# Attention scores in two-bank groups only, rounds written out, and the last turn's end in two halves

## The diff under test

All banks of a query tile are cut into pairs, so that a round has 68 groups. Since 68 is no multiple of 3 or 9, the slot and buffer of a group follow from its number over all rounds (`turn_of`), and the loops over rounds of TensorE, ScalarE and GpSimd are written out. In the last turn of the feed-forward network the products of the first two token tiles are made together, then those of the third and of the fourth; VectorE does the norm and the residual of the first pair, then of the second, and each pair is stored on its own.

```diff
+def turn_of(u, i, buffers):
+    return (u * NGR + i) % buffers
...
 def score_groups():
     groups = []
     for qt, banks in score_banks():
-        cuts = [1] + [2] * ((len(banks) - 2) // 2) + [1]
-        ...
-        for i, c in enumerate(cuts):
-            groups.append((qt, banks[at_:at_ + c], i == len(cuts) - 1))
-            at_ += c
+        for i in range(0, len(banks), 2):
+            groups.append((qt, banks[i:i + 2], i == len(banks) - 2))
...
         # gpsimd
-            mask(probs[i % NPB], ...).then_inc(masked, 1)
+            mask(probs[turn_of(u, i, NPB)], ...).then_inc(masked, 1)
-        with pool.Fori(0, END) as u:
+        for u in range(END):
...
         # scalar
-                nc.scalar.activation(probs[i % NPB][:, 0:n], p_s[i % NSB][:, 0:n],
+                nc.scalar.activation(probs[turn_of(u, i, NPB)][:, 0:n], p_s[turn_of(u, i, NSB)][:, 0:n],
                                      ACT.Exp).then_inc(probs_ready, 1)
-        with act.Fori(1, NU) as u:
+        for u in range(1, NU):
             body(u, False)
...
         # tensor: the same for p_s and probs in scores and values, and
-        peeled(pe, NU, body)
+        for u in range(NU):
+            body(u, u == 0, u == NU - 1)
...
-def ln_stats(nc, g, step, n, tile, var_ready):
+def ln_stats(nc, g, step, n, tile, var_ready, j0=0, j1=TG):     # and ln_apply: tiles j0 to j1
...
         # sync, after the last turn
-                    sp.wait_ge(ob_ready, NG)
-                    store(NG - 1)
+                    for b in range(2):
+                        pair = slice(2 * b, 2 * b + 2)
+                        sp.wait_ge(ob_ready, NG + b)
+                        sp.dma_start(ov[NG - 1, :, pair], ob[:, pair]).then_inc(out_done, 16)
...
         # tensor, the last product of a turn
-                            use(D, *[[... for p, c in order] for j in range(TG)])
+                            ends = [[... for p, c in order] for j in range(TG)]
+                            for together in (ends[:2], ends[2:3], ends[3:]) if last else (ends,):
+                                use(D, *together)
...
         # scalar, after the last turn
-                    tail(NG - 1)
+                    for b in range(2):
+                        pair = slice(2 * b, 2 * b + 2)
+                        act.wait_ge(var_f, NG + b)
+                        nc.scalar.activation(g.sd[:, 2, pair], g.mv[:, 2, pair, 1], ACT.Sqrt).then_inc(std_f, 1)
...
         # vector
+                def end_pair(step, b):
+                    j0, j1 = 2 * b, 2 * b + 2
+                    wait_apart(dve, passed, y_ready, at(NG - 1, TG, TG + j1))
+                    ln_stats(nc, g, step, 2, y_tile, var_f, j0, j1)
+                    dve.wait_ge(std_f, NG + b)
+                    ln_apply(nc, g, step, 2, y_tile, y_tile, j0, j1)
+                    step.join()
+                    dve.wait_ge(out_done, NG * 16)
+                    nc.vector.tensor_tensor(ob[:, j0:j1], y[:, j0:j1], x2[:, (NG - 1) % 2, j0:j1],
+                                            ALU.add).then_inc(ob_ready, 1)
...
+                        if last:
+                            step = Chain(dve, passed, step_f, at(it, LN_STEPS, 0))
+                        for b in range(2):
+                            for j in (2 * b, 2 * b + 1):
+                                put_y(j)
+                            if last:
+                                end_pair(step, b)
                     peeled(dve, NG, body)
-                    tail_end(NG - 1, tail_start(NG - 1))
```

More of the change, by code:

```diff
@@ L150, in score_groups @@
     for qt, banks in score_banks():
-        cuts = [1] + [2] * ((len(banks) - 2) // 2) + [1]
-        assert sum(cuts) == len(banks)
-        at_ = 0
-        for i, c in enumerate(cuts):
-            groups.append((qt, banks[at_:at_ + c], i == len(cuts) - 1))
-            at_ += c
+        assert len(banks) % 2 == 0
+        for i in range(0, len(banks), 2):
+            groups.append((qt, banks[i:i + 2], i == len(banks) - 2))
     return groups
@@ L173 @@
 LAG = 4
-assert NGR % NPB == 0 and NGR % NSB == 0
+assert NGR % 2 == 0
 HAS_TRI = [any(tri for _, tri in banks) for _, banks, _ in GROUPS]
@@ L1078, in put_mask @@
             wait_apart(pool, passed, probs_ready, at(u, NGR, i + 1 + NSB))
-            mask(probs[i % NPB], [tuple(tri) for _, tri in GROUPS[i][1]]).then_inc(masked, 1)
+            mask(probs[turn_of(u, i, NPB)], [tuple(tri) for _, tri in GROUPS[i][1]]).then_inc(masked, 1)
         MASKS = [i for i in range(NGR) if HAS_TRI[i]]
         pool.memset(g.ones[:], 1.0).then_inc(ones_ready, 1)
-        with pool.Fori(0, END) as u:
+        for u in range(END):
             for i in MASKS:
@@ L1121, in scores @@
                 rows = slice((h % 2) * PARTS, (h % 2 + 1) * PARTS)
-                ins = pe.matmul(p_s[i % NSB][:, n * QW + c:n * QW + c + w],
+                ins = pe.matmul(p_s[turn_of(u, i, NSB)][:, n * QW + c:n * QW + c + w],
                                 KT[rows, h // 2, kb * P:(kb + 1) * P],
@@ L1145, in values @@
                     ins = pe.matmul(p_o[order % 2][h * STRIP:(h + 1) * STRIP, q0:q0 + w],
-                                    V[:, kb, h, :], probs[i % NPB][:, n * QW + c:n * QW + c + w],
+                                    V[:, kb, h, :], probs[turn_of(u, i, NPB)][:, n * QW + c:n * QW + c + w],
                                     start=(kb == KPQ * qt), stop=(kb == (0 if qt else 3)),
@@ L1308, in split_xf, with ln_apply @@
     nc.vector.tensor_tensor(lo, bank_tokens(bank), hi.bitcast(F32), ALU.subtract).then_inc(ready, 1)
-def ln_stats(nc, g, step, n, tile, var_ready):
-    for j in range(TG):
+def ln_stats(nc, g, step, n, tile, var_ready, j0=0, j1=TG):
+    for j in range(j0, j1):
         step.add(nc.vector.bn_stats(g.st[:, n, j], tile(j)))
     step.join()
-    for j in range(TG):
+    for j in range(j0, j1):
         step.add(nc.vector.bn_aggr(g.mv[:, n, j], g.st[:, n, j]))
     step.join()
[L1319 to L1325, removed]
+    nc.vector.tensor_scalar(g.mv[:, n, j0:j1, 1], g.mv[:, n, j0:j1, 1], LN_EPS, None,
+                            ALU.add).then_inc(var_ready, 1)
+def ln_apply(nc, g, step, n, tile, out, j0=0, j1=TG):
+    step(nc.vector.reciprocal(g.rs[:, n, j0:j1], g.sd[:, n, j0:j1]))
+    for j in range(j0, j1):
         step.add(nc.vector.tensor_scalar(out(j), tile(j), g.mv[:, n, j, 0:1], g.rs[:, n, j:j + 1],
@@ L1513, in program @@
                     peeled(sp, NG, body)
-                    sp.wait_ge(ob_ready, NG)
-                    store(NG - 1)
-                    sp.wait_ge(out_done, (NG + 1) * 16)
+                    for b in range(2):
+                        pair = slice(2 * b, 2 * b + 2)
+                        sp.wait_ge(ob_ready, NG + b)
+                        sp.dma_start(ov[NG - 1, :, pair], ob[:, pair]).then_inc(out_done, 16)
+                    sp.wait_ge(out_done, (NG + 2) * 16)
                     sp.wait_ge(at_in, NG * 16)
@@ L1599, in body @@
                         if exact:
-                            use(D, *[[(ha_s[:, p, c, toks[j]], W3[:, c, :], 2 * (2 * HC + c) + p if j == 0 else None)
-                                      for p, c in order] for j in range(TG)])
+                            ends = [[(ha_s[:, p, c, toks[j]], W3[:, c, :], 2 * (2 * HC + c) + p if j == 0 else None)
+                                     for p, c in order] for j in range(TG)]
+                            for together in (ends[:2], ends[2:3], ends[3:]) if last else (ends,):
+                                use(D, *together)
                         else:
@@ L1741, in body, with put_y @@
                                                               bank_tokens(p_mix[b][:])).then_inc(xs_ready, 2)
-                        for j in range(TG):
+                        def put_y(j):
                             n = 4 * HC + j
```

## The computation

```python
x = x + _layernorm(attn(_layernorm(x)))        # causal softmax attention, RMS norm and rope on q and k
x = x + _layernorm(ffn(_layernorm(x)))

def ffn(x):                                    # ternary weights, a scale for each output
    h = silu(tlin(x, w1)) * tlin(x, w2)        # 256 -> 1024
    h = gelu(tlin(h, h1)); h = gelu(tlin(h, h2))   # 1024 -> 1024, exact gelu
    return tlin(h, w3)                         # 1024 -> 256
```

## Where the time went without the edit

| | |
|---|---|
| median of 3 runs (lowest, highest) | 1336.36 us (1336.24, 1336.67) |
| the profiled execution: time, span | 1336.11 us, 1334.4 us |
| TensorE busy | 1305.6 us, 98% of the span |
| VectorE, ScalarE, GpSimd busy | 753.9, 752.4, 193.5 us |
| first and last exponential start at | 125.1 and 642.7 us |
| two copies of the same query tile's sum in neighbouring rounds | 351.71 and 415.59 us, a round of 63.9 us |
| last 64 products (128x256), from about | 1313.3 to 1320.4 us |
| store of a turn, issue to landing, median | 2.9 us |

### Profiler output for the unedited kernel

How to read it: one execution, slowest core, us unless ns; L and a number is a source line. 1 busy time by engine, 2 the same in 40 slices (tenths; PEclk the granted TensorE clock), 3 DMA queues, 4 the chain that set the end, 5 groups by cost and what they waited for, 6 DMA issues and landing times.

```text
span 1334.4 us, 24595 instructions
## 1 busy us (share of the span) xinstructions
PE 1305.6 (98%) x7554; PEld 823.9 (62%) x7554; DVE 753.9 (56%) x1445; ACT 752.4 (56%) x1018; POOL 193.5 (15%) x368
## 2 busy tenths in 40 slices
PE   6998999999999999999999999999999999999996
PEld 3665333333333333333688888888888888888885
DVE  6996174737373744254772845738457375473733
ACT  4677999999999999999522313212222122222311
POOL 4666030303131212122000000000000000000000
PEclk9998999999999999999999999999999999999998
DMA  5579744445354445330110100101001000010000
GB/s 185 206 263 258 220 120 131 119 119 126 110 138 122 125 114 127 90 99 5 41 40 0 49 1 0 47 0 47 0 0 47 0 31 16 0 47 0 16 0 18
DMA packets 65882, 102.76 MB, mean 77 GB/s; under 512 B 13088, under 2 KB 27296, under 8 KB 64416
## 3 DMA queue, kind: packets, MB, share of 16 engines
q1 hardware_dynamic: 65824, 102.06, 26.4%
HBM read 68.45 MB, written 33.55 MB: 76 GB/s over the span
## 4 chain that ended last, share of the span: by engine, by line
PE 89%; DVE 4%; SPq 2%; issue 1%; DMA 1%; ACT 1%; POOL 0%; DVEq 0%; ACTq 0%; POOLq 0%
PE psum L1563 48%; PE psum L1145 23%; PE psum L1122 15%; PE psum L1279 2%; SPq L678 1%; SPq L418 1%; DMA qk_parts<-lo 1%; DVE ra L643 1%; DVE lo L565 1%; DVE ms L584 1%; DVE rb L645 1%; DVE g_stats L516 0%; DMA X<-x 0%; PE psum L1289 0%; DVE ri L590 0%
## 5 line engine op out<-in xcount | busy, mean ns | idle before, releaser
L1101 ACT ACTIVATE probs<-psum 128x1024 f32<-128x1024 f32 (+1 forms) x576 | 506.3, 1026 | 11.2 <-PE psum L1122 9.0
L1145 PE MATMUL psum<-probs,V 128*32 128x512 f32 (+3 forms) x2560 | 326.1, 541 | 0.0
L1122 PEld LDWEIGHTS psum<-QT,KT 64*128 64x128 f32 x1280 | 112.4, 186 | 238.5 <-ACT probs L1101 221.9
L1641 ACT ACTIVATE temp<-psum,S_scales 128x512 f32<-128x512 f32 x128 | 86.6, 688 | 275.9 <-PE psum L1563 272.7
L1563 PE MATMUL psum<-ha_s,Wr 128*128 128x512 f32 x1024 | 235.1, 391 | 0.0
L1563 PE MATMUL psum<-hb_s,Wr 128*128 128x512 f32 x1024 | 234.1, 390 | 0.0
L1122 PE MATMUL psum<-QT,KT 64*128 64x512 f32 (+3 forms) x1280 | 227.3, 423 | 3.4 <-ACTq L1094 1.7
L1563 PEld LDWEIGHTS psum<-ha_s,Wr 128*128 128x128 f32 x1024 | 192.2, 188 | 40.1
L1563 PEld LDWEIGHTS psum<-hb_s,Wr 128*128 128x128 f32 x1024 | 191.7, 188 | 39.5
L1071 POOL TENSOR_SCALAR_AFFINE_SELECT probs<-probs 128x256 f32<-128x256 f32 (+1 forms) x288 | 111.8, 408 | 377.5 <-ACT probs L1101 371.0
L1190 DVE COPY o_sb<-psum 128x512 f32<-128x512 f32 x32 | 22.0, 688 | 213.5 <-PE psum L1145 213.4
(11 more groups left out here) (95 smaller groups left out, 902.5 us busy)
## 6 DMA issues: line engine op xcount, KB each, us to landing
KT<-qk_parts SPq DMA_DIRECT2D x256, 64.0 KB, 2.3
QT<-qk_parts SPq DMA_DIRECT2D x256, 64.0 KB, 2.3
staged<-wffn SPq DMA_DIRECT2D x11, 1024.0 KB, 5.2
v_all<-vst SPq DMA_DIRECT2D x8, 1024.0 KB, 5.5
qk_parts<-hi SPq DMA_DIRECT2D x16, 512.0 KB, 5.3
qk_parts<-lo SPq DMA_DIRECT2D x16, 512.0 KB, 7.2
V<-v_all SPq DMA_DIRECT2D x32, 256.0 KB, 3.2
x_in<-x SPq DMA_DIRECT2D x9, 512.0 KB, 3.9
```

Source lines behind the costliest of these rows:

```text
L1101: nc.scalar.activation(probs[i % NPB][:, 0:n], p_s[i % NSB][:, 0:n], ACT.Exp).then_inc(probs_ready, 1)
L1122: ins = pe.matmul(p_s[i % NSB][:, n * QW + c:n * QW + c + w], KT[rows, h // 2, kb * P:(kb + 1) * P], QT[rows, h // 2, qt * QW + q0:qt * QW ...
L1145: ins = pe.matmul(p_o[order % 2][h * STRIP:(h + 1) * STRIP, q0:q0 + w], V[:, kb, h, :], probs[i % NPB][:, n * QW + c:n * QW + c + w], star ...
L1641: nc.scalar.activation(dst, bank[n % NBK][:], ACT.Gelu, scale=S[:, layer, m:m + 1]).then_inc(h23_ready, 1)
```

## Expected

The prediction took ScalarE's exponentials to set the pace in attention, with TensorE almost level. From 1336.4 us it took 10 us for attention and 2.8 us for the end, giving about 1323.5 us, between 1317 and 1330.

## Measured

The edit saved 1.3% of the run time.

The changed kernel takes 1319.29 us (median of 4 runs, 1317.7 to 1321.05) against 1336.3 us before: ratio 0.9874, 95% interval 0.9856 to 0.9892, 17.0 us faster. 1323.5 us was predicted, in a range of 1317 to 1330. The profiled execution of the changed kernel took 1317.71 us, with a span of 1316.0 us.

What follows compares the result with a forecast made beforehand.

Steps and rivals of the forecast that it cites:

- ScalarE sets the pace, not TensorE: In steady attention, ScalarE's exponentials were taken to bound the kernel, about 0.92 us per two-bank group, with TensorE almost level.
- Merging the one-bank groups: In attention, turning 64 one-bank activations into 32 two-bank ones was taken to save 10 us.
- the mean durations of the activations: For ScalarE in attention, 64 x 0.669 - 32 x 1.071 was to take away 8.5 us.
- the pace: In attention, 68 groups at 0.92 us were to give 62.4 us a round against 63.9, 12 us over eight rounds.
- Part of the idle time goes too: In attention, some ScalarE idling was to vanish as no step makes only two one-bank scores; no separate size given.
- Writing the rounds out costs nothing: Writing out the loops over rounds was expected to cost nothing.
- The split end saves 2.8 us: At the kernel's end, handling tiles in two pairs was to save 2.1 us plus perhaps 0.7 us, 2.8 us.
- VectorE's chain: At the end, the 7.2 us chain from last product to store was to shorten with two tiles, saving 2.1 us.
- the end after the last addition: At the kernel's end, the smaller last store was to save perhaps 0.7 us.
- The way to slower: At 32 query-tile changes, longer TensorE steps idle ScalarE half a microsecond: 16 us more, about 1340 us; slower had chance 0.05.

## Looking back

### Why the prediction was right

**The main cause.** The kernel got faster because ScalarE, which set the pace of most of attention, has 544 exponentials of two banks instead of 512 of two banks and 64 of one, and no longer waits for scores behind the ones of one bank: a round went from 63.9 to 62.35 us and attention from 520.4 to 506.7 us, 13.7 of the 17.0 us. Of the 1.55 us a round, some 0.3 us is ScalarE's own work and some 1.3 us exponentials that came late.

- *ScalarE sets the pace, not TensorE, which looks 98% busy.* Right for the steady stretches, and shown for the changed kernel: when an eighth of the columns was taken from the exponentials off the diagonal, and TensorE's longest chain of products in a step kept its length, a round went from 62.35 to 60.3 us and the kernel to 1300.7 us. In the kernel before this was read from the trace only, and behind the one-bank groups it was the other way round, as told below. TensorE's limit is close: its step fell from 1.83 to 1.66 us and no further, and ScalarE began to idle, 2.1 us a round, about 1.5 us of it where TensorE itself waited for loads.
- *Merging the one-bank groups is worth about 10 us in attention.* Right in kind, too small: 13.7 us. The forecast took 8.5 us from the mean durations of the activations (64 x 0.669 - 32 x 1.071), 12 us from the pace (68 groups against a round of 63.9 us; the 62.4 us that it gives for them needs 0.917 us a group, with 0.92 it is 62.6), and a value between. The pace was the right reading: a round now takes 62.35 us, 68 x 0.917, and eight rounds at 63.90 - 62.35 = 1.55 us give 12.4 us of the 13.7. The terms were mis-sized. "Part of the idle time goes too" stood for 1.5 us between 8.5 and 10, but exponentials that came late had cost 1.29 us a round, about 10 us in eight rounds, and the saving in work, put at 8.5 us, was about 2.2 us, as worked out below. That these two errors nearly made up for each other is luck; the pace holds both.
- *Why mean durations mislead here.* The records of neighbouring activations overlap: 544 of them with a mean of 1285 ns make 499.9 us busy, 0.919 us each. Before, the mean of a two-bank one was 1071 ns at the same pace. A longer record didn't mean a slower engine; where the scores had only just come, the record of a two-bank one was 1.02 us. The Trainium skill, in "Perfetto Trace Analysis", section "DVE / Act Engine Instruction", lets the recorded time run until the write is acknowledged, and the next instruction begin before that; the trace agrees as far as the overlap goes, 1285 - 919 = 366 ns on average.
- *What a merge is worth in ScalarE's work.* 6.4 us of busy time over 32 merges is 0.20 us each, but busy time counts overlapping records once, so a late exponential, which overlaps less, adds to it. The ends of single records tell the two apart. In the six middle rounds of the kernel before, an exponential with work queued up ended 0.917 us after the one ahead of it if it had two banks, and 0.49 us if it had one. Here are two one-bank exponentials and the next two of two banks (start and duration in us; each record from a window of its own):

```profile
429.22 0.68 ACT L1101 ACTIVATE probs<-psum 128x512 f32<-128x512 f32 x1
429.70 0.69 ACT L1101 ACTIVATE probs<-psum 128x512 f32<-128x512 f32 x1
430.52 1.02 ACT L1101 ACTIVATE probs<-psum 128x1024 f32<-128x1024 f32 x1
431.44 1.02 ACT L1101 ACTIVATE probs<-psum 128x1024 f32<-128x1024 f32 x1
```

Two one-bank exponentials take 0.98 us where one of two banks takes 0.917: 0.07 us a merge, 0.28 us a round, about 2.2 us in eight rounds. The Trainium skill, in "ScalarE: Activation LUTs", section "What ACT_TABLE_LOAD costs", gives an activation 186 ns plus 0.833 ns a column, less 93 ns of overlap back to back; as an estimate by that page a merge saves 93 ns, 3 us in all. The trace shows somewhat less.

- *Behind one-bank groups ScalarE waits for scores.* This is the larger part. The first two-bank exponential behind such a pair, the third record above, ended 1.15 us after the one ahead of it, and the one behind the pair ahead of a round's last query tile 1.37 us, instead of 0.917. Late ends add up to 1.29 us a round, 1.15 us of it behind the four pairs; in the changed kernel there are none in the middle rounds. With the 0.28 us of work that makes 1.57 us, against the 1.55 us by which the round got shorter. TensorE's score part beside that third record took 0.67 us, as when it doesn't have to wait, and not 0.84 us, so here TensorE was the later one:

```profile
429.05 1.00 PE psum L1145 x8
430.04 0.67 PE psum L1122 x4
430.72 1.00 PE psum L1145 x8
```

As idle time only part of this shows: 0.7 us in a round of 63.9 us before, and none after, where ScalarE is busy for 62.35 of 62.35 us. With the same eight one-bank groups moved to the end of their query tiles the kernel took 1336.2 us, the idle time stayed at 0.7 us a round and the round at 63.9 us. So between these two cuts neither their place nor the way in which the heads fall into TensorE's steps made the difference, but that they are there. Why a small group lets ScalarE run dry (it has about half as much to do while TensorE does a step) was read from the trace and not tried by itself, and neither was the number of TensorE's steps, which fell with the groups from 36 to 34 a round.

- *Writing the rounds out costs nothing.* Right within the noise: with the loops written out and nothing else changed the kernel took 1335.8 us, ratio 0.9995 (0.9985 to 1.0004). It only makes a number of groups possible that three slots and nine buffers don't divide.
- *The split end saves 2.8 us.* Right: 2.75 us in the traces, and 2.3 us by medians when the end of before was put back alone (1321.6 us), though four runs each that differ by up to 3.3 us don't settle that figure by themselves. The first pair was expected to finish 0.8 us after the last product and finished 0.5 us after it. Two sizes were off and made up for each other: VectorE's chain saved 1.56 us instead of 2.1, and the end after the last addition 1.2 us instead of 0.7. The first was too high because the forecast counted all 7.2 us of the old chain as lying behind the last product; the products before ended at 1321.15 us and not at about 1320.4, so VectorE had begun 0.68 us earlier and 6.49 us lay behind them.
- *The way to slower, ScalarE idling at every change of query tile.* It didn't happen; the idle time before exponentials fell from 11.2 to 3.7 us.

Half a microsecond of the 17.0 isn't accounted for by the two parts (13.7 + 2.75). The four runs after lie at 1317.7 and at 1321 us, two each, and the stage ahead of attention varies by up to 2 us between executions, so this is within what single executions differ by. Why the runs fall into two groups isn't known: the profile is of one at 1317.7 us.

### What to carry to other kernels

When two engines are nearly level, take the length of a steady step and ask which of its parts is a wait; then count what the pacing engine does per round at that pace, idle time included, and not with mean durations of its records. A small group among large ones costs its fixed part, here 0.28 us a round, and, as here, several times as much (1.29 us a round) because the pacing engine finishes it before the other has its next work ready, so an uneven cut that only serves the arithmetic of buffer numbers is worth undoing. An end that runs after the last product can be cut into parts that start under that product; with four tiles in two pairs it gave 2.75 us of 13.25.

### What the runs showed of the hardware

The clock that TensorE was granted in the first stage isn't the same in every execution: from 18 to 26 us it was 0.79 of 2.4 GHz on average in the profile before and 1.00 in the one after, though the code of this stage is the same (before, then after):

```profile
18.00:26.00 8.00, 6.21 (x18) 3.46 (x19) 5.98 (x19) 3.76 (x10) 4.66 (x4) 0.79 0.03 11
```

```profile
18.00:26.00 8.00, 6.56 (x26) 3.84 (x25) 7.57 (x23) 5.30 (x15) 4.91 (x5) 1.00 0.08 25
```

The 0.79 is a mean of stretches at 2.4 and at 1.2 GHz. In the changed kernel with shorter exponentials it was 0.79 again and in the other three 1.00, so it doesn't go with the change. The busy share of TensorE in this stretch doesn't tell them apart either; with the one-bank groups moved it was the lowest and the clock stayed at 1.00:

```profile
18.00:26.00 8.00, 5.88 (x24) 3.45 (x23) 7.07 (x24) 3.79 (x11) 3.85 (x4) 1.00 0.03 10
```

Exponentials began at 125.1 and 124.7 us in the two profiles with 0.79, at 123.1 to 123.7 us in three with 1.00, but at 124.9 us in this last one, also with 1.00. So the clock alone doesn't account for the late starts, and what does isn't known. A start that differs by 2 us for the same code is worth looking at before differences of that size are put down to a change.
